# Five layer norms with the scale applied behind the transposition, in a two-layer perceiver kernel

### Which function is being tuned?

```python
def _layernorm(x, axis=-1, eps=1e-05):
    m = jnp.mean(x, axis=axis, keepdims=True)
    v = jnp.var(x, axis=axis, keepdims=True)
    return (x - m) / jnp.sqrt(v + eps)
...
x = x + _L0_xattn_ref(_layernorm(x), ctx_1024, ...)   # gated cross attention
x = x + _L0_attn_ref(_layernorm(x), ...)              # differential attention
x = x + _L0_ffn_ref(_layernorm(x), ...)               # 8 experts, 2 chosen, RMS norm with ln_w ahead
x = x + _L1_xattn_ref(_layernorm(x), ctx_1024, ...)   # cross attention, 512 keys
x = x + _L1_attn_ref(_layernorm(x), ...)              # causal attention with ALiBi
x = x + _L1_ffn_ref(_layernorm(x), ...)               # 8 experts and a shared one, 1 chosen
```

### Which lines change?

For n = 1 to 5, `yN` now holds only the centred state and is transposed without waiting for GpSimd. When the inverse deviation `rs` is there, TensorE multiplies it, broadcast along the columns, by the identity (`spread_rstd`), so that a PSUM bank holds the inverse deviation of every token along the free axis on all partitions. VectorE first copies the transposed tile to `zT` and then multiplies `zT` by that bank into `yT` (`scaled`). Work given as `meanwhile` now comes after `yN`. Background products and fillers are placed anew: some `bg` pieces stand between the transposition, the spreading and the wait for `yT`, and seven groups of fillers are dropped or cut.

```diff
-FILL = dict(start=6, s0=1, y2=1, e1=1, a1=2, y3=1, qx=2, x=4, ox=2, v=1, y5=1, v3=1, s3=3, o3=8, y6=1)
-PIECES = dict(g=4, o0=4, a1=16, x=8)
+FILL = dict(start=6, s0=1, qx=2, x=4, y5=1, v3=1, s3=3, o3=5, y6=1)
+PIECES = dict(g=4)
...
+        R_BANK = (1, 4, 5, 6, 5)
... VectorE, layernorm(k, n, src, meanwhile)
                 v.bn_aggr(mv[:, n, :], st6[:, n, :]).then_inc(s["var"], 1)
+                if n == 0:
+                    v.wait_ge(s["rstd"], k + 1)
+                    v.tensor_scalar(yN[:], src, mv[:, n, 0:1], rs[:, k:k + 1], ALU.subtract, ALU.mult).then_inc(s["yN"], 1)
+                    return
+                v.wait_ge(s["var"], k + 1)
+                v.wait_ge(s["yN_turned"], 2 * n - 1)
+                v.tensor_scalar(yN[:], src, mv[:, n, 0:1], None, ALU.subtract).then_inc(s["yN"], 1)
                 if meanwhile:
                     meanwhile()
-                v.wait_ge(s["rstd"], k + 1)
-                if n:
-                    v.wait_ge(s["yN_turned"], n)
-                v.tensor_scalar(yN[:], src, mv[:, n, 0:1], rs[:, k:k + 1], ALU.subtract, ALU.mult).then_inc(s["yN"], 1)
+
+            def scaled(n, gain=None):
+
+                v.wait_ge(s["yN_turned"], 2 * n)
+                if gain is None:
+                    v.tensor_copy(zT[:], PS[:, 7, 0:P]).then_inc(s["v_step"], 1)
+                else:
+                    v.tensor_scalar(zT[:], PS[:, 7, 0:P], gain, (1.0 + RMS_EPS) ** -0.5, ALU.mult, ALU.mult).then_inc(s["v_step"], 1)
+                v.wait_ge(s["v_step"], step())
+                v.wait_ge(s["yN_turned"], 2 * n + 1)
+                v.tensor_tensor(yT[:], zT[:], PS[:, R_BANK[n - 1], 0:P], ALU.mult).then_inc(s["yT"], 1)
...
             layernorm(1, 1, xs[1][:], shares)
-            v.wait_ge(s["yN_turned"], 2)
-            v.tensor_copy(yT[:], PS[:, 7, 0:P]).then_inc(s["yT"], 1)
+            scaled(1)
... and likewise at the four other norms; the RMS norm's gain goes into scaled(2, cv(C_LNW))
... TensorE
+            def spread_rstd(n):
+
+                k = (1, 3, 4, 5, 6)[n - 1]
+                t.wait_ge(s["rstd"], k + 1)
+                mm(PS[:, R_BANK[n - 1], 0:P], rs[:, k:k + 1].broadcast_to([P, P]), ident).then_inc(s["yN_turned"], 1)
...
-            bg(PIECES["o0"])
+            bg(1)
             turn_y(2)
-            fill(1, FILL["y2"])
+            bg(1)
+            spread_rstd(1)
+            bg(2)
...
-            bg(PIECES["a1"])
+            bg(12)
             turn_y(3)
-            fill(5, FILL["y3"])
+            bg(1)
+            spread_rstd(2)
+            bg(3)
...
-            bg(PIECES["x"])
+            bg(7)
             turn_y(4)
-            fill(6, FILL["v"])
+            spread_rstd(3)
+            bg(1)
...
-            fill(3, FILL["ox"])
             turn_y(5)
+            spread_rstd(4)
             fill(3, FILL["y5"])
...
             fill(3, FILL["o3"])
             turn_y(6)
+            spread_rstd(5)
             fill(3, FILL["y6"])
```

More of the change, by code:

```diff
@@ L153, in build @@
         yT = sb("yT", [P, D])
+        zT = sb("zT", [P, D])
         xs = [x0] + [sb(f"x{i}", [P, D]) for i in range(1, 7)]
@@ L541, in _ @@
             v.wait_ge(s["x"], 2)
[L542 to L549, removed]
+            layernorm(3, 2, xs[2][:])
+            scaled(2, cv(C_LNW))
             def route(n, bias):
@@ L618, in _ @@
             layernorm(4, 3, xs[3][:])
-            v.wait_ge(s["yN_turned"], 4)
-            v.tensor_copy(yT[:], PS[:, 7, 0:P]).then_inc(s["yT"], 1)
+            scaled(3)
             v.wait_ge(s["qx_mm"], 1)
@@ L680, in _ @@
             layernorm(5, 4, x4, lambda: residual(R_BPROJ, x4))
-            v.wait_ge(s["yN_turned"], 5)
-            v.tensor_copy(yT[:], PS[:, 7, 0:P]).then_inc(s["yT"], 1)
+            scaled(4)
             v.wait_ge(s["q3_mm"], 1)
@@ L710, in _ @@
             layernorm(6, 5, x5, keep)
-            v.wait_ge(s["yN_turned"], 6)
-            v.tensor_copy(yT[:], PS[:, 7, 0:P]).then_inc(s["yT"], 1)
+            scaled(5)
             route(1, None)
```

### Where does the old version spend its time?

One profiled execution on the slowest core, in us unless ns is written; L12 is line 12 of the kernel. 1 busy time (PEld: TensorE's weight loads), 2 busy tenths in 40 slices (PEclk: granted clock), 3 DMA queues, 4 the chain that ended last, 5 costly groups with the idle time before them and its releaser, 6 DMA issues.

```text
span 111.9 us, 2599 instructions
## 1 busy us (share of the span) xinstructions
PE 101.9 (91%) x989; PEld 85.7 (77%) x989; DVE 65.0 (58%) x206; ACT 49.6 (44%) x131; POOL 11.2 (10%) x37
## 2 busy tenths in 40 slices
PE   6999899979999999999989768989969979999991
PEld 6885697857789999999976435747956858899990
DVE  0314644876632966655556867889854684275552
ACT  5011424488263444444850969578600471042220
POOL 2401007002210100000013011010001000100000
DMA  2899999999999600000000000000000000000000
GB/s 54 245 369 415 348 359 417 416 422 426 455 430 385 266 10 3 0 0 6 0 0 0 0 0 0 6 3 0 6 0 0 0 6 0 0 0 0 0 6 23
DMA packets 3339, 14.20 MB, mean 127 GB/s; under 512 B 504, under 2 KB 1152, under 8 KB 2432
## 3 DMA queue, kind: packets, MB, share of 16 engines
q1 hardware_dynamic: 3328, 14.04, 32.1%
HBM read 13.98 MB, written 0.07 MB: 125 GB/s over the span
## 4 chain that ended last, share of the span: by engine, by line
PE 79%; DVE 14%; ACT 2%; issue 2%; POOL 1%; DVEq 0%; POOLq 0%
PE PS L885 71%; PE PS L1178 5%; DVE nmx L628 5%; PE PS L890 1%; PE PS L1065 1%; DVE ex L467 1%; DVE um L486 1%; ACT xe L838 1%; DVE mx L465 1%; DVE m L402 1%; DVE ctxT L638 1%; DVE ctxN L638 1%; ACT vb L762 1%; ACT e L780 1%; POOL rs L328 0%
## 5 line engine op out<-in xcount | busy, mean ns | idle before, releaser
L885 PE MATMUL PS<-yT,wab 128*128 128x128 f32 x128 | 15.8, 276 | 0.2 <-DVE yT L549 0.2
L885 PEld LDWEIGHTS PS<-yT,wab 128*128 128x128 f32 x128 | 14.9, 192 | 0.4 <-DVE yT L549 0.4
L831 ACT ACTIVATE sa<-PS,head 128x128 f32<-128x128 f32 x32 | 9.2, 367 | 12.2 <-PE PS L885 12.2
L838 ACT ACTIVATE xe<-PS,nmx 128x512 f32<-128x512 f32 x16 | 10.8, 686 | 6.5 <-DVE nmx L628 6.5
L572 DVE SCALAR_TENSOR_TENSOR hT<-PS,head,sa 128x128 f32<-128x128 f32 x32 | 9.1, 343 | 6.8 <-ACT sa L831 3.7
L885 PE MATMUL PS<-blank 128*128 128x128 f32 (+1 forms) x69 | 12.1, 313 | 1.0 <-POOL blank L315 1.0
L1178 PE MATMUL PS<-head,xe 128*128 128x128 f32 x64 | 10.0, 284 | 2.2 <-ACT xe L838 1.4
L1178 PEld LDWEIGHTS PS<-head,xe 128*128 128x128 f32 x64 | 6.8, 140 | 6.7 <-ACT xe L838 4.4
L628 DVE TENSOR_REDUCE nmx<-PS 128x1 f32<-128x512 f32 x16 | 9.9, 684 | 3.3 <-PE PS L885 3.3
L885 PEld LDWEIGHTS PS<-blank 128*128 128x128 f32 (+1 forms) x69 | 10.1, 211 | 2.2 <-POOL blank L315 1.0
L885 PE MATMUL PS<-yT,wgu 128*128 128x128 f32 x72 | 9.5, 278 | 0.2 <-DVE yT L712 0.2
(11 more groups left out here) (213 smaller groups left out, 172.4 us busy)
## 6 DMA issues: line engine op xcount, KB each, us to landing
wab<-in_wab SPq DMA_DIRECT2D x4, 1024.0 KB, 15.7
wgu<-in_wgu SPq DMA_DIRECT2D x1, 2304.0 KB, 25.2
wdn<-in_wdn SPq DMA_DIRECT2D x4, 512.0 KB, 16.5
wdo<-in_wdo SPq DMA_DIRECT2D x1, 1152.0 KB, 27.5
ctxT<-in_early SPq DMA_DIRECT2D x2, 512.0 KB, 5.6
ctxN<-in_ctxN SPq DMA_DIRECT2D x1, 1024.0 KB, 8.5
w<-in_w SPq DMA_DIRECT2D x1, 512.0 KB, 8.8
w<-in_w SPq DMA_DIRECT2D x1, 384.0 KB, 6.5
```

What stands on the lines that cost most here:

```text
L831: a.activation(sa[:, n % 4], PS[:, ab_banks(e, f)[0], f * P:(f + 1) * P], ACT.Silu, bias=cv(C_B1A + n)).then_inc(s["sa"], 1)
L838: a.activation(xe[:, n % 3], PS[:, n % NJ, :], ACT.Exp, bias=nmx[:, n:n + 1], accum_out=smx[:, n:n + 1]).then_inc(s["xe"], 1)
L885: return t.matmul(o, lhsT, rhs, start=start, stop=stop, skip_group_check=True)
```

### How long did it take before?

| | |
|---|---|
| time, median of 3 runs | 114.51 us (114.26 to 114.81) |
| the profiled execution's own time | 114.09 us |
| its span in the trace | 111.9 us |
| PE (TensorE) busy | 101.9 us, 91%, 989 instructions |
| DVE (VectorE) busy | 65.0 us, 58%, 206 instructions |
| ACT (ScalarE) busy | 49.6 us, 44% |
| POOL (GpSimd) busy | 11.2 us, 10% |
| chain that ended last | PE 79%, DVE 14%, ACT 2%, issue 2%, POOL 1% |

### What was predicted before the run?

Around each norm one chain through GpSimd's power was taken to bound the kernel, no engine's total; 3 x 0.28 + 2 x 0.33, about 1.5 us off, gave 113.0 us, range 112.4 to 113.9.

### Did it help?

Change in run time: -1.4%.

| | before | after |
|---|---|---|
| time, median | 114.39 us (113.85 to 114.81, 4 runs) | 112.94 us (112.08 to 113.13, 4 runs) |
| ratio to before, 95% interval | | 0.9859 (0.9823 to 0.9895) |
| the profiled execution's own time | 114.09 us | 112.89 us |
| its span | 111.9 us | 110.5 us |
| first statistics of the first changed norm, to the last VectorE operation | 16.66 to 109.59: 92.93 us | 16.39 to 108.14: 91.75 us |

The kernel is 1.45 us faster by the medians.

A forecast was written before the change was run, and what follows sets the result against it.

The forecast's parts named there:

- the power bounds each norm: At all five norms: GpSimd's power (56.86 to 57.41 at the third) precedes normalisation, transposition and copy on one chain.
- The spreading product hidden under the copy: In each norm: spreading at about 57.45 to 57.79 (third norm), hidden under the copy to zT, 57.60 to 57.89.
- The last two norms, 0.33 each: Fourth and fifth norms, source in PSUM: the operation taken out costs 0.41 instead of 0.35, so 0.33 us gained each.
- The first two norms, 0.3 each: First and second norms, background products ahead of the transposition, 0.23 us of TensorE each: 0.3 us of gain stays.
- The sum of 1.5 us: All five norms together: 3 x 0.28 + 2 x 0.33, about 1.5 us gained.
- Nothing given back behind the norms: Behind each norm the chain goes straight on, so nothing gives the gain of about 1.5 us back.
- The clock, the way to the other side: Fewer fillers idle TensorE; clock halved for some 2 us behind one norm costs about 2 us, near 115.1 (slower: 0.04).

### Why the prediction came out

The main cause: in each of the five norms VectorE waited for a power on GpSimd, 0.55 us long, before it could make the tile that TensorE transposes. With that wait left out altogether the kernel took 111.74 us against 114.49. The change lets the subtraction and the transposition run beside the power, clears TensorE's order so that they can, and pays for it with one more VectorE product per norm. The forecast was 113.0 us with a range of 112.4 to 113.9, and the kernel took 112.94 us (114.39 before). The direction and the mechanism were right; the sizes of the terms were partly not, and a scatter of the start helped to fill the gap.

**That the power bounds each norm: right, but not it alone.** The forecast put the power's wait on the path of all five norms. With no wait for the power at all, and nothing added for that, the kernel took 111.74 us against 114.49, and 2.98 us less than the same kernel with the wait when both are counted from the first changed norm to the end. In the changed kernel no power is on the chain that ended last. Before the change, however, only the third norm had its power on the chain. At the other four TensorE came from its earlier work to the transposition 0.06 to 0.26 us after the tile was ready, so two paths had to be shortened together.

**That rescaling and placement act together: not said, and it mattered.** The forecast took the placement as given and spoke of it only for the first two norms. The runs showed that each half alone is worth nothing or less: the new placement with the old norms 114.3 us (ratio 1.0002), the new norms with the old placement 115.24 us (ratio 1.0055, slower). With the new norms and the old placement the centred tile lay ready for up to 1.0 us while TensorE did background products or zero fillers; with the old norms and the new placement TensorE stood idle and waited for the tile, and GpSimd was on the chain at all five norms.

**The spreading product hidden under the copy: the step that failed.** The forecast gave it 0.34 us, about the length of a transposition, so that it would end ahead of the copy. It is a float32 product: two records in the trace, 0.49 us at the last three norms and 0.39 at the first two, where it follows other products without a break. At the third norm it ended at 57.11, 0.11 behind the copy, and the last VectorE product started 0.11 after that, so the norm gave 0.14 us instead of 0.27. Done as a transposition, in one instruction of 0.27 to 0.32 us, the spreading gave 0.31 at this norm and took 0.58 us off the five norms in the trace (0.61 up to the end), although the time of the whole kernel did not show it. The Trainium skill, page "FP8 and Floating Point Precision", section "TensorE Precision Notes", says that a true float32 product takes four passes through the array. By that page an estimate for four passes of 128 columns at 2.4 GHz is 0.21 us. The trace agrees as far as it goes: background products start every 0.22 to 0.23 us.

**The last two norms, 0.33 each: not right.** They gave 0.23 each. The forecast added 0.06 because from PSUM the subtraction with multiplication takes 0.41 us. But a subtraction from PSUM still stands ahead of the transposition, so by the forecast's own path nothing more than at the third norm comes off, unless the subtraction alone is shorter. It is: 0.35 us. With the spreading in one instruction the two norms gave 0.29 and 0.36. At the fourth the tile was ready at 83.78 and TensorE, busy with products of a zero tile, transposed it at 83.97.

**The first two norms, 0.3 each: the second right, the first not.** The second gave 0.31, and as forecast TensorE's order set it (at 0.22 us per background product, where the forecast took 0.23): its products follow one another up to the first product of the sublayer at 32.40, and `yT` was ready at 32.29. The first gave 0.17. A background product stands between its transposition and its spreading, so the spreading began at 17.89, although the power had ended at 17.56; it ended at 18.28, and VectorE waited 0.23 us for it. With that background product still in place and the spreading in one instruction this norm gave 0.28, so here too most of what was missing was the length of the spreading.

**The sum of 1.5 us: close for a wrong reason, in part by luck.** By the trace the five norms gave 1.08 us (12.05 to 10.97), the stretches between them 0.1, together 1.18 from the first changed norm to the end. Another 0.27 us of the difference between the two profiles arose ahead of the first changed norm, where both kernels are alike. In seven of the eight profiles of these kernels that start lay between 16.39 and 17.33 us, and in one at 18.41, though nothing ahead of it differs between them. Two things moved it: the wait for the context, and the length of the same early products. In the profile with 18.41 seven float32 products of 128 x 128 x 128 that start between 4.95 and 8.27 took 0.63 to 0.80 us each, and the last four of them took 0.39 in each of the other profiles, with the granted clock shown as 1.00 in all; the cause is not known. Run once more with more rounds the change measured a ratio of 0.9881 (0.9837 to 0.9924), 1.4 us. That interval holds 1.2 us, and the first one (0.9823 to 0.9895) has it at its edge. How much of the measured 1.4 is the norms' 1.2 and how much scatter, the runs can't tell; on that chip the spans of the runs that the ratio compares had medians of 112.3 us before and 110.7 after, 1.6 apart.

**Nothing given back behind the norms: right.** First product of one norm to the statistics of the next took 11.51, 23.07, 25.32 and 8.09 us before and 11.47, 23.01, 25.31 and 8.10 after; the end 12.89 both times.

**The clock, the way to the other side: did not happen.** With eight fillers fewer the granted clock was 1.00 around the fourth norm, as before, and 0.997 to 1.0 over the whole kernel.

### What carries over to other kernels?

A wait for a small statistic can be taken off a chain by applying it behind a linear step (here a transposition) that does not need it; what it is worth at most is found by letting the kernel use an old value, and what it costs is the extra operation behind. An engine with filler work in its order has to be given a new order in the same change: here either half alone brought nothing, and the rescaling alone made the kernel slower. Where scatter ahead of the change (here up to 0.9 us and once 2.0) is as large as the effect or nearly so, compare the traces from the first changed instruction to the last one.

### What did the runs show of the hardware?

- A float32 product of 128 x 128 x 128 took two records and 0.49 us where it waited for its operand, 0.39 us where it followed other products without a break. A transposition of the same tile took one record and 0.27 to 0.33. The transposition mode also spreads a column: its operand may be a column broadcast to 128, and it then took 0.27 to 0.32 us.
- A subtraction alone is shorter than subtraction and multiplication in one VectorE operation: 0.31 against 0.35 us from SBUF (0.40 at one norm), 0.35 against 0.41 from PSUM.
- GpSimd's power on 128 x 1 took 0.55 to 0.57 us whether or not VectorE worked on a 128 x 128 tile beside it.
- From the end of a product that VectorE waited for to the start of the VectorE operation 0.10 to 0.11 us passed in the changed norms, where the wait stood behind one for VectorE's own copy; the copy behind a transposition started 0.03 to 0.04 us after it.
